# Attention scores on 32-row tiles of TensorE, two quads of heads side by side

**Profile.** The page is one execution under the profiler, slowest core; times in us unless marked ns, Lnnn a source line. Parts: engine busy times, 40 slices in busy tenths (PEclk is TensorE's granted clock), DMA queues, the critical chain, the costliest instruction groups (busy, mean ns, idle before and its releaser), DMA issues.

```text
span 995.5 us, 15973 instructions
## 1 busy us (share of the span) xinstructions
PE 808.8 (81%) x4408; PEld 444.4 (45%) x4408; DVE 724.9 (73%) x1714; ACT 518.0 (52%) x2194; POOL 373.0 (37%) x263
## 2 busy tenths in 40 slices
PE   6665999799676699799776689979977769779975
PEld 2222555466332365456433345546632336455642
DVE  1998565589899474578999847458889966666781
ACT  3532664488542284378743156528864317327861
POOL 1475404333275231354165521324417534134410
PEclk9699899699998699899988879969999869889995
DMA  5221000001021000000112100000102100000000
GB/s 206 75 80 32 7 2 2 1 1 49 22 75 46 21 2 2 1 1 1 49 54 64 33 13 1 2 1 1 41 13 75 48 11 2 1 1 1 1 2 11
DMA packets 12175, 26.15 MB, mean 26 GB/s; under 512 B 1520, under 2 KB 1904, under 8 KB 11952
## 3 DMA queue, kind: packets, MB, share of 16 engines
q1 hardware_dynamic: 12080, 25.04, 7.8%
HBM read 23.86 MB, written 1.18 MB: 25 GB/s over the span
## 4 chain that ended last, share of the span: by engine, by line
PE 51%; DVE 28%; issue 13%; ACT 4%; POOL 2%; DVEq 1%; ACTq 0%; POOLq 0%
PE ps L500 13%; DVE h L996 10%; PE ps L511 6%; DVE d_bx L988 5%; PE ps L524 4%; PE ps L592 3%; PE ps L354 2%; PE ps L629 2%; PE ps L423 2%; PE ps L420 2%; PE ps L483 2%; ACT prob L792 2%; DVE prob_T L1063 2%; PE ps L422 1%; PE ps L540 1%
## 5 line engine op out<-in xcount | busy, mean ns | idle before, releaser
L792 ACT ACTIVATE prob<-ps,n_max 128x120 f32<-128x120 f32 (+1 forms) x768 | 268.9, 387 | 28.7 <-DVE n_max L1055 28.7
L1256 POOL TENSOR_TENSOR k_exp<-k_T,const_w 128x960 f32<-128x960 f32 (+1 forms) x92 | 169.9, 1867 | 263.0 <-ACT k_T L744 187.1
L500 PE MATMUL ps<-k_exp,q_T 128*128 128x480 f32 (+1 forms) x384 | 212.0, 638 | 15.7 <-ACT q_T L752 8.7
L1245 POOL TENSOR_TENSOR hc<-h,c_s 128x512 f32<-128x512 f32 x124 | 157.2, 1270 | 168.1 <-DVE h L996 167.5
L1055 DVE TENSOR_REDUCE n_max<-ps 128x4 f32<-128x480 f32 (+1 forms) x192 | 127.8, 665 | 99.1 <-PE ps L500 97.4
L792 ACT ACTIVATION_READ_ACCUMULATOR prob<-ps,n_max 128x1 f32 x768 | 176.9, 230 | 0.0
L730 ACT ACTIVATE ps<-dt,neg_a 128x508 f32<-128x508 f32 x128 | 87.7, 687 | 138.1 <-DVE h L996 137.4
L996 DVE TENSOR_TENSOR_SCAN h<-ps,d_bx 128x512 f32<-128x512 f32 x128 | 154.4, 1214 | 0.0
L432 PE MATMUL ps<-hc,const_w 128*128 128x512 f32 x248 | 133.8, 663 | 13.2 <-POOL hc L1245 13.1
L511 PEld LDWEIGHTS ps<-const_w,prob 128*120 128x120 f32 (+1 forms) x768 | 90.0, 140 | 115.5 <-ACT prob L792 66.4
L1063 DVE COPY prob_T<-ps 120x512 f32<-120x512 f32 (+1 forms) x192 | 130.8, 681 | 10.0 <-PE ps L524 4.8
(11 more groups left out here) (140 smaller groups left out, 1045.2 us busy)
## 6 DMA issues: line engine op xcount, KB each, us to landing
c_s<-c_rows SPq DMA_DIRECT2D x64, 256.0 KB, 3.2
rest_w<-rest_w_dram SPq DMA_DIRECT2D x1, 2888.0 KB, 11.5
x_pad<-x_pad_dram SPq DMA_DIRECT2D x4, 262.0 KB, 3.1
x<-x_tok_dram SPq DMA_DIRECT2D x4, 256.0 KB, 2.7
out_dram<-x SPq DMA_DIRECT2D x4, 256.0 KB, 2.1
mamba_w<-mamba_w_dram SPq DMA_DIRECT2D x1, 818.0 KB, 4.6
u<-conv_rep_dram SPq DMA_DIRECT2D x1, 512.0 KB, 5.5
ctx_T<-ctx_T_dram SPq DMA_DIRECT2D x4, 120.0 KB, 2.5
```

What stands on the lines that cost most here:

```text
L500: nc.tensor.matmul(S[k % NS][:, 0:HQ * keys], q_T[:, s * LEN:(s + 1) * LEN], k_exp[s % 2][:, q * HQ:(q + 1) * HQ, 0:keys], start=True, sto ...
L792: ex = nc.scalar.activation(prob[k % NP][:, h_, 0:keys], S[k % NS][:, h_ * keys:(h_ + 1) * keys], ACT.Exp, bias=n_max[k % NP][:, h_:h_ + 1 ...
L1245: nc.gpsimd.tensor_tensor(hc[i % (2 * NM)][:, :], h[n % NM][:, j, :], c_s[n % NCS][:, :], ALU.mult).then_inc(m_hc, 1)
L1256: nc.gpsimd.tensor_tensor(*masked_k(s, half, 2, ATTN[a]["keys"]), ALU.mult).then_inc(at[a, "km"], 1)
```

**Old kernel.**

| what | before |
|---|---|
| median of 3 runs | 995.56 us (993.74 to 995.95) |
| the profiled execution's own time | 997.29 us |
| its span | 995.5 us |
| TensorE matmul busy | 808.8 us (81%) |
| TensorE weight load busy | 444.4 us (45%) |
| VectorE busy | 724.9 us (73%) |
| ScalarE busy | 518.0 us (52%) |
| GpSimd busy | 373.0 us (37%) |
| score matmuls, 384 instructions | 212.0 us busy |
| masked keys on GpSimd, 92 instructions | 169.9 us busy |

**Reference program.**

```python
qh = (q @ Wq + bq).reshape(B, LQ, 16, 8).transpose(0, 2, 1, 3)
kh = (k @ Wk + bk).reshape(B, LKV, 16, 8).transpose(0, 2, 1, 3)
vh = (v @ Wv + bv).reshape(B, LKV, 16, 8).transpose(0, 2, 1, 3)
scores = jnp.einsum('bhqd,bhkd->bhqk', qh, kh) * scale
attn = softmax(scores, axis=-1)
out = jnp.einsum('bhqk,bhkd->bhqd', attn, vh)
x = layernorm(x + out.transpose(0, 2, 1, 3).reshape(B, LQ, 128) @ Wo + bo)
```

**Patch.** A quad of heads holds 32 features, which are 32 neighbouring partitions of the queries and keys. Scores now contract over these 32 rows alone, on the row tile of TensorE that starts there. So a mask for the four heads of a quad serves all quads at once, and `k_exp` has 4 instead of 16 copies. The scores of two quads are issued one after the other at every second step. There are four score banks; the fourth was the second output bank. The outputs of the values are still double, but the transposed reciprocals and the output projection have one place each, with waits for it. The first mask of `s1` is one VectorE instruction in place of two on VectorE and one on GpSimd.

```diff
-    ... head_mask=(128, HEADS) ...
+    ... head_mask=(128, HQ) ...
-NS, NP, NT = 3, 4, 2
+NS, NP, NT = 4, 4, 2
-        k_exp = [sb(f"k_exp{i}", [128, HEADS, LEN]) for i in range(2)]
+        k_exp = [sb(f"k_exp{i}", [128, HQ, LEN]) for i in range(2)]
-        S = [ps[:, i, :] for i in (4, 5, 0)]
+        S = [ps[:, i, :] for i in (4, 5, 0, 3)]
-        O = [ps[:, 2, :], ps[:, 3, :]]
-        O_PV, O_R, O_PROJ = ([o[:, i * 128:(i + 1) * 128] for o in O] for i in (0, 1, 3))
+        O = [ps[:, 2, i * 128:(i + 1) * 128] for i in range(4)]
+        O_PV, O_R, O_PROJ = O[0:2], O[2], O[3]
-        def masked_k(s, part, parts, keys):
+        def masked_k(s, keys):
-            shape, heads = [128, HEADS // parts, keys], slice(part * HEADS // parts, (part + 1) * HEADS // parts)
-            return (k_exp[s % 2][:, heads, 0:keys], k_T[:, s, 0:keys].unsqueeze(1).to_broadcast(shape),
-                    W("head_mask")[:, heads].unsqueeze(2).to_broadcast(shape))
+            shape = [128, HQ, keys]
+            return (k_exp[s % 2][:, :, 0:keys], k_T[:, s, 0:keys].unsqueeze(1).to_broadcast(shape),
+                    W("head_mask").unsqueeze(2).to_broadcast(shape))
...
                 def scores(k):
                     if q == 0:
                         after_seq(pe, chain, g, "q", i)
-                    if k < QUADS // 2 and a == "s1":
-                        pe.wait_ge(at[a, "km0"], g * (QUADS // 2) + k + 1)
-                    elif q % 2 == 0:
-                        pe.wait_ge(at[a, "km"], km_count(chain, g, i, q // 2))
+                        after_seq(pe, chain, g, "km", i)
                     if k >= NS:
                         after_step(pe, chain, g, "e", k - NS)
-                    nc.tensor.matmul(S[k % NS][:, 0:HQ * keys], q_T[:, s * LEN:(s + 1) * LEN],
-                                     k_exp[s % 2][:, q * HQ:(q + 1) * HQ, 0:keys],
-                                     start=True, stop=True).then_inc(at[a, "s"], 1)
+                    rows = slice(32 * q, 32 * q + 32)
+                    nc.tensor.matmul(S[k % NS][:, 0:HQ * keys], q_T[rows, s * LEN:(s + 1) * LEN],
+                                     k_exp[s % 2][rows, :, 0:keys], start=True, stop=True,
+                                     tile_position=(32 * q, 0)).then_inc(at[a, "s"], 1)
                 def values(i):
                     if i >= 2:
-                        after_seq(pe, chain, g, "r", i - 2)
+                        after_seq(pe, chain, g, "oT", i - 2)
                 def transpose_r(i):
+                    if i >= 1:
+                        after_seq(pe, chain, g, "rT", i - 1)
                 def out_proj(i):
+                    if i >= 1:
+                        after_seq(pe, chain, g, "r", i - 1)
...
-                for k in range(NS - 1):
+                for k in range(PAIR):
                     scores(k)
...
-                    if k + NS - 1 < steps:
-                        scores(k + NS - 1)
+                    if k % PAIR == 0 and k + PAIR < steps:
+                        for ahead in range(PAIR):
+                            scores(k + PAIR + ahead)
...
                 def mask_first():
-                    for quarter in range(QUADS // 2):
-                        nc.vector.tensor_tensor(*masked_k(0, quarter, QUADS, ATTN["s1"]["keys"]), ALU.mult).then_inc(at["s1", "km0"], 1)
+                    nc.vector.tensor_tensor(*masked_k(0, ATTN["s1"]["keys"]), ALU.mult).then_inc(at["s1", "km"], 1)
...
-                for i in range(SG * len(chain)):
+                for i in range(int(chain[0] == "s1"), SG * len(chain)):
-                    for half in range(int(i == 0 and a == "s1"), 2):
-                        nc.gpsimd.tensor_tensor(*masked_k(s, half, 2, ATTN[a]["keys"]), ALU.mult).then_inc(at[a, "km"], 1)
+                    nc.gpsimd.tensor_tensor(*masked_k(s, ATTN[a]["keys"]), ALU.mult).then_inc(at[a, "km"], 1)
```

More of the change, by code:

```diff
@@ L50 @@
     ffn_w1=(128, FFN_TILES * 128), ffn_b1=(128, FFN_TILES), ffn_w2=(128, FFN_TILES * 128), ffn_b2=(1, DM))
-CONST_W = dict(ident=(128, 128), head_mask=(128, HEADS), rank=(128, EXPERTS), ones=(128, 128))
+CONST_W = dict(ident=(128, 128), head_mask=(128, HQ), rank=(128, EXPERTS), ones=(128, 128))
 def columns(blob):
@@ L233, in build @@
         for a in ATTN:
-            for n in ("qkv", "q", "k", "v", "km0", "km", "s", "m", "e", "t", "pt", "o", "rt", "rp", "rT", "oT", "op", "r", "st", "mv"):
+            for n in ("qkv", "q", "k", "v", "km", "s", "m", "e", "t", "pt", "o", "rt", "rp", "rT", "oT", "op", "r", "st", "mv"):
                 at[a, n] = sem(f"{a}_{n}")
@@ L282, in to_project @@
             return i + SG if i is not None and i + SG < SG * len(chain) else None
-        def km_count(chain, g, i, half):
-            first = int(i < SG and chain[0] != "x0")
-            return g * (2 * SG - first) + 2 * (i % SG) + half + 1 - first
         def pair_count(g, p):
@@ L530, in transpose_r @@
                     after_seq(pe, chain, g, "rt", i)
-                    nc.tensor.transpose(O_R[i % 2], r_tok[i % 2][:, :, :].rearrange("p h d -> p (h d)"),
+                    if i >= 1:
+                        after_seq(pe, chain, g, "rT", i - 1)
+                    nc.tensor.transpose(O_R, r_tok[i % 2][:, :, :].rearrange("p h d -> p (h d)"),
                                         ident).then_inc(at[chain[i // SG], "rp"], 1)
@@ L537, in out_proj @@
                     after_seq(pe, chain, g, "oT", i)
+                    if i >= 1:
+                        after_seq(pe, chain, g, "r", i - 1)
                     if bias:
-                        nc.tensor.matmul(O_PROJ[i % 2], ones_row, W(f"{a}_bo"), start=True, stop=False)
-                    nc.tensor.matmul(O_PROJ[i % 2], o_T[i % 2][:, :], W(f"{a}_wo"),
+                        nc.tensor.matmul(O_PROJ, ones_row, W(f"{a}_bo"), start=True, stop=False)
+                    nc.tensor.matmul(O_PROJ, o_T[i % 2][:, :], W(f"{a}_wo"),
                                      start=not bias, stop=True).then_inc(at[a, "op"], 1)
@@ L798, in copy_r @@
                     after_seq(act, chain, g, "rp", i)
-                    nc.scalar.copy(r_T[i % 2][:, :], O_R[i % 2]).then_inc(at[chain[i // SG], "rT"], 1)
+                    nc.scalar.copy(r_T[i % 2][:, :], O_R).then_inc(at[chain[i // SG], "rT"], 1)
                 def seed(i):
@@ L1098, in residual @@
                     twice = 2.0 if ATTN[a]["own"] else 1.0
-                    nc.vector.scalar_tensor_tensor(res[:, s, :], xs[l][:, s, :], twice, O_PROJ[i % 2],
+                    nc.vector.scalar_tensor_tensor(res[:, s, :], xs[l][:, s, :], twice, O_PROJ,
                                                    op0=ALU.mult, op1=ALU.add).then_inc(at[a, "r"], 1)
@@ L1316 @@
     const = dict(
-        ident=np.eye(128, dtype=np.float32), head_mask=(p[:, None] // DK == np.arange(HEADS)).astype(np.float32),
+        ident=np.eye(128, dtype=np.float32), head_mask=(p[:, None] // DK % HQ == np.arange(HQ)).astype(np.float32),
         rank=np.broadcast_to(EXPERTS - np.arange(EXPERTS, dtype=np.float32), (128, EXPERTS)),
```

**After the run.** The kernel now needs 5.2% more time.

| | before | after |
|---|---|---|
| median | 995.57 us (993.74 to 995.95, 4 runs) | 1046.87 us (1043.39 to 1052.62, 4 runs) |
| ratio to before, 95% interval | | 1.0525 (1.0468 to 1.0581) |
| span of the profiled execution | 995.5 us | 1042.2 us |
| mean granted clock | 0.894 | 0.803 |

The kernel became 51.3 us slower. The granted clock takes two levels in these traces, 1.00 (2.4 GHz) and 0.50 (1.2 GHz), so a stretch at a mean clock of c has spent the share 2 x (1 - c) of its length at the lower one. For the whole execution that is 211 us before and 411 us after.

A forecast was written before the change was run, and what follows sets the result against it. The prediction took TensorE to bound most of the attention stage, with VectorE taking over after the change. From 995.6 us it subtracted 31 us for the sequences and 6 us for the chain starts, giving 958 us, range 940 to 988 us.

The forecast's parts named there:

- TensorE sets the pace over most of an attention stage: In a 36.0 us stretch of the second chain, TensorE is busy 35.88 us; one sequence takes 8.40 us.
- Two quads on different row tiles overlap: Score matmuls of 0.81 us overlap in twos, taking 1.62 us per sequence off TensorE and leaving 6.8 us.
- The granted clock stays where it was: Assumed in the attention stages: clock 1.00 in the dense stretch, 0.90 in the next; no term for a fall.
- the rival: Clock falls to 0.75 in attention stages, TensorE needs 9.1 us a sequence, about 1015 us; chance of any slowdown over 0.2%: 0.12.
- At full clock a sequence takes 7.5 us: In TensorE-paced attention, VectorE's 7.2 us plus waits give 7.5 us, 0.9 us less for some 34 sequences: 31 us.
- The four score banks and the shared output bank cost nothing: In the attention chains, their waits are for work long done, so they add no time.
- The smaller mask and the overlapped first scores give 6 us at the starts: At each chain's start, a shorter mask and overlapped first scores save about 0.8 us, eight times: 6 us.

**Why the prediction was wrong.**

**The cause.** The kernel went from 995.6 to 1046.9 us because TensorE ran at half clock through much of the attention chains. With nothing but the score matmuls put back to 128 rows, the changed kernel takes 1004.7 us, and the chains spend 54.7 us at half clock instead of 243.9 us (55.5 us before). The work that the change doesn't touch shows it as well: in the first chain of the second group, at half clock, the 32 value instructions of a sequence take 1.91 us instead of 1.01 us, and TensorE is busy for 10.00 of 10.00 us in a stretch just before. Why the clock stays low with the row tiles is open: they bring fewer rows in use and more changes between matmuls of different row counts, and no run separates these.

The 51 us split so:

| part | us | from |
|---|---|---|
| small mask, four score banks, one output bank | -8 | 987.1 - 995.6, full rows, one quad per step |
| two quads issued at every second step | +18 | 1004.7 - 987.1, full rows |
| 32-row tiles in place of 128 rows | +42 | 1046.9 - 1004.7 |
| of these, half clock | about +59 | estimate: 189 us more at half clock x 0.31 us |
| of these, the overlap | about -17 | estimate: the remainder |

The 0.31 us is taken from two profiles, with and without four warming matmuls at each chain's start, which changed the chains from 511.2 to 483.7 us and their part at half clock from 243.9 to 155.0 us. The two estimates are only as good as that one rate; the three differences above them are measured, each to within some 4 us (the runs with full rows spread from 999.0 to 1016.7 us). They are steps in this order and would differ in another one, as it takes the issue in pairs for the tiles to overlap: the old kernel with lone row tiles took 1228.7 us.

**TensorE sets the pace over most of an attention stage.** Right. In the dense stretch of the old kernel a sequence took 8.40 us with TensorE busy for 35.88 of 36.0 us, and the loss came through the same engine.

**Two quads on different row tiles overlap.** Right, with the size off. I had counted 0.81 us for the pair. At full clock the pair takes 1.05 us, and two full-row matmuls 1.62 us; so 0.57 us per pair are saved and not 0.81 us. The overlap itself is all but complete, as a lone 32-row matmul takes 1.00 us already. What the sum lacked is the step from the 0.81 us of a 128-row matmul to this 1.00 us. Full-row matmuls pay such a step too. In the kernel before, in order of start (start, us, what; the us include what overlaps the next):

```profile
466.35 0.38 PE L423 MATMUL ps<-rest_w,ctx_T 64*120 64x128 f32 x2
466.66 1.07 PE L500 MATMUL ps<-k_exp,q_T 128*128 128x480 f32 x2
467.57 0.60 PE L511 MATMUL ps<-const_w,prob 128*120 128x128 f32 x4
468.00 0.97 PE L500 MATMUL ps<-k_exp,q_T 128*128 128x480 f32 x2
468.81 0.64 PE L511 MATMUL ps<-const_w,prob 128*120 128x128 f32 x4
```

Behind a matmul of 64 rows (L423) the 128-row score matmul takes 0.91 us to the start of the next, behind one of 128 rows 0.81 us. So a change of the row count costs about 0.1 us (an estimate: 0.91 - 0.81), and one on either side of a 32-row matmul makes 0.81 + 0.2 = 1.0 us, the time measured. No run tested this by itself.

The Trainium skill, "TensorE: Matmul & The Clock Gate", section "Measured speedup vs the span model", has a measured speedup of 3.07 for four row tiles of 512 columns; no run here has four at once. Against lone 32-row matmuls this case has 2.00/1.05 = 1.9 for two, but against the full-row matmuls that they replaced only 1.62/1.05 = 1.5.

**The granted clock stays where it was.** This is the step that failed. I had a fall of the clock to 0.75 as the rival, at 1015 us, gave a slower kernel a chance of 0.12, and put no term for it into the sum. In the eight chains the mean clock was 0.76 (243.9 of 511.2 us at half), so the rival's condition came about, and at 1046.9 us even its price was 32 us too low: it had 6.8 us of TensorE work a sequence, where 7.3 us were measured, and nothing for the order of issue. I had read the clock of the old kernel (1.00 in the dense stretch) as something the stage has, when it belonged to the 128-row matmuls that the change took away. Three runs bear it out, by the mean clock of the whole run: 0.803 in the changed kernel, 0.898 with 128 rows back, 0.744 (and 1228.7 us) in the old kernel with only the rows cut, 0.853 in the changed kernel with a full-row matmul ahead of each pair. The Trainium skill, same page, section "What's actually happening", says that activity releases the throttle and that the gate follows how busy TensorE has been. By that, a TensorE which the trace shows as busy without a gap would be at full clock. Here it was at 0.50 for 10 us of unbroken work, and in the old kernel with lone row tiles it rose to 1.00 and fell back to 0.50 within 74 us without a gap. So the measurement decides: time busy in the trace is not all that counts.

**At full clock a sequence takes 7.5 us.** Too low. It takes 8.18 us, measured between two pairs of scores of the changed kernel's second chain, where the clock is 1.00:

```profile
479.89 0.29 DVE o_T L1089
480.23 0.48 PE ps L536 x2
480.71 0.42 PE ps L537 x2
481.13 0.22 PE ps L478 x2
481.35 0.41 PE ps L415 x2
481.76 0.22 PE ps L418 x2
481.98 1.05 PE ps L493 x4
...
490.16 1.05 PE ps L493 x4
```

No engine is full there. Around it, in a stretch of 10 us (busy us and count of PE, PEld, DVE, ACT and POOL, clock, DMA share, GB/s):

```profile
475.00:485.00 10.00, 8.88 (x77) 5.40 (x77) 9.20 (x27) 9.14 (x52) 1.10 (x2) 1.00 0.00 1
```

TensorE works 8.88 of 10 us, which is 7.3 us of a sequence's 8.18 and not the 6.8 us of the sum. VectorE hands a scaled output to TensorE (L1089 to L536), and the output projection, the next projection and a whole pair of scores stand in TensorE's list before VectorE gets its next scores. I had added up the busy times and allowed 0.3 us for waits, but VectorE, the busiest engine, works 9.20 of 10 us there, 7.5 us of the 8.18, and the loop from it through TensorE and back adds the other 0.7 us. So even without the clock the gain would have been about 0.2 us a sequence and not 0.9 us.

**The four score banks and the shared output bank cost nothing.** Nothing speaks against it: in the changed kernel TensorE shows no wait for what frees a place of the output bank. But the sum had no term for the order of issue, and that one costs. With full rows and one quad per step the kernel takes 987.1 us, with two quads at every second step 1004.7 us, and TensorE's waits for the scaled outputs grow from 2.4 to 14.2 us. That the two matmuls in a row do it by holding up the transposes behind them is likely, not shown.

**The smaller mask and the overlapped first scores give 6 us at the starts.** Not shown. The kernel with the small mask and the new banks alone is 8 us faster than the old one, but not at the starts alone: in the profiles the chains from the first score matmul on are 8.0 us shorter, with 14.3 us less at half clock, and all that lies outside them 3.3 us. Its clock is higher too (0.907 in the profile, 0.894 before). Its two runs at 0.901 and 0.902 took 991.3 and 988.4 us, while runs of the old kernel at 0.899 took 994.7 to 995.3 us. So some 3 to 7 us are left at nearly the same clock, from few runs. The nearness to 6 us is in part luck.

**What to carry to other kernels.**

A matmul's time in the trace is only half its price: where TensorE sets the pace, look at the granted clock and ask which instructions were there when it rose, before making them narrower. Two row tiles back to back saved 0.57 us here at full clock, but no whole kernel with them beat the old one; a lone one was slower than the full matmul (1.00 against 0.81 us). Count how often the row count changes from one matmul to the next, as each change cost about 0.1 us here (an estimate). And when one engine is relieved, follow the loop of hand-overs between the engines; a batch of two put into an in-order list can cost what the relief gave, here 18 us.

**What the hardware showed beyond the expected.**

- TensorE can be busy for 10.00 of 10.00 us and stay at the lower clock level, with 32-row scores, 128-row transposes and 64-row projections in that stretch. In the same chain of the kernel before, with 128-row scores, the clock is 1.00 from 345 us on, 5 us after the first scores, and the whole chain has 0.95.
- A lone 32-row fp32 matmul of 480 columns takes 1.00 us at full clock, the 128-row one 0.81 us, and two 32-row ones on neighbouring tiles 1.05 us together. The transposes next to the lone ones take 0.58 us for a quad, where the kernel before has 0.44 to 0.56 us in its dense stretch. A 128-row score matmul of the kernel before takes 0.91 us from its start to the next behind a 64-row matmul and 0.81 us behind a 128-row one. A price for each change of the row count would explain both; it was not tried by itself.
- Four 128-row matmuls of 512 columns at the start of a chain lifted the clock of the first chain of a group from 0.62 to 0.78 and of one second chain from 0.86 to 0.97; the second chain of the second group stayed at 0.83, and the first chain of the first group hardly moved (0.71 to 0.72). Which share of full-row work would hold it throughout stays open.
